# Cross attention and routed experts on one core: expert tiles moved into the last attention steps, from four lists

### What is the reference?

```python
# x, ctx: (32, 128, 256)
def layer(x, ctx):
    q = layernorm(x)                                  # k = v = ctx, 4 heads of 64
    ig, fg = gates(concat([q, ctx, ctx]))             # two small products
    cs = cumsum(log_sigmoid(fg), axis=2)
    log_D = where(ltr, cs - swap(cs), -inf) + swap(ig)
    D = exp(log_D - max(log_D))
    C = (q @ k.T) / 8 * D                             # per head
    norm = maximum(abs(sum(C)), exp(-max(log_D)))
    x = x + headnorm((C / (norm + 1e-6)) @ v) * scale
    f = layernorm(x).reshape(-1, 256)                 # 4096 tokens
    top_w, top_i = top_k(softmax(f @ router_w.T), 2)  # 8 experts, top 2
    h = gelu(f @ w1[e])                               # 256 -> 1024, exact gelu
    y = h @ w2[e]                                     # 1024 -> 256
    return x + sum over the two experts of top_w * y
```

### What does the change do?

The one list becomes four: after steps 3, 5, 7 and 9 a list is made, of 9, 16, 16 and 30 tiles, from the rows counted so far. The first three take only whole tiles, in order of experts, and the last takes what is left. Tiles of lists 1 to 3 are run in quarters between the parts of steps 4 to 9 (4, 5, 8, 8, 8 and 8 tiles), the last 30 afterwards. A tile's second product follows its first a whole tile later, the conversion of the experts is moved to five steps with up to two experts each, the transposes share one PSUM bank, the heads' values and the small products another, and the tiles' buffers lie in `wcv1` and in buffers of their own in place of attention's. ScalarE loads its table of functions twice a step from step 4 on, and issues some transfers.

```diff
-SPLIT = {e - 1: (e,) for e in range(NE)}
+SPLIT = {-1: (0,), 0: (1, 2), 1: (3, 4), 2: (5, 6), 3: (7,)}
+BEATS = {4: 4, 5: 5, 6: 8, 7: 8, 8: 8, 9: 8}
+STAGES = {3: (0, 9), 5: (9, 25), 7: (25, 41), 9: (41, TILES)}
+U = sum(BEATS.values())
...
-        T0, T1, K0, K1, D0, D1, UB, SB = bank
-        TB, KB, DB = [T0, T1], [K0, K1], [D0, D1]
-        VB = [UB, UB, K0, K1]
+        TB, K0, K1, H0, H1, Y0, Y1, SB = bank
+        KB, DB, HB, YB = [K0, K1], [H0, H1], [H0, H1], [Y0, Y1]
+        def v_bank(g, b):
+            return ([Y0, Y1] if g < min(BEATS) else [SB, SB])[b] if b < 2 else KB[b - 2]
...
+        def quarters(T, part, lo, hi):
+            n = 4 * BEATS.get(T, 0)
+            q0 = 4 * first_beat(T)
+            for q in range(q0 + n * lo // 32, q0 + n * hi // 32):
+                i = q // 4
+                part(q % 4, i, i % RING, i % OUT, i // RING)
...
+            def load_weights(i, k, it):          # SyncE
+                e = sp.value_load(tab[0:1, 0, i:i + 1], min_val=0, max_val=NE - 1)
+                need = sp.value_load(tab[0:1, 2, i:i + 1], min_val=0, max_val=1)
+                w_e = wsplit[bass.ds(e, 1)].rearrange("o p n -> (o p) n")
+                for half, s_free, s_loaded in ((0, s_h, s_wr1), (1, s_m2, s_wr2)):
+                    after(sp, s_free, 2 * (i - RING + 1))
+                    for part in range(PIECES):
+                        n = 2 * W1 // PIECES
+                        at_ = slice((half * PIECES + part) * n, (half * PIECES + part + 1) * n)
+                        sp.dma_start(wring[:, k, at_], w_e[:, at_], cond=need).then_inc(s_loaded[k], 16)
+            def load_tiles(T):
+                j0, j1 = STAGES[T]
+                listed = T - 1
+                sp.wait_ge(s_tab, 1 + sorted(STAGES).index(T))
+                if j0 == 0:
+                    for p in range(2):
+                        sp.wait_ge(s_wo[p], 16 * NE // 2)
+                    for i in range(RING):
+                        load_weights(i, i, 0)
+                for p in range(2):
+                    sp.wait_ge(s_sc[p], 16 * (2 * G * ((listed + 1 - p) // 2) + 1))
+                if j1 == TILES:
+                    sp.wait_ge(s_pad, 16 * NE)
+                for i in range(j0, j1):
+                    load_rows(i, i % RING, i // RING)
+                    if i >= RING:
+                        load_weights(i, i % RING, i // RING)
...
+            def part(s, i, k, o, it):            # TensorE
+                prev = (i - 1, (k - 1) % RING, (o - 1) % OUT, it - (k == 0))
+                if s == 0:
+                    hidden(i, k, it, 0)
+                    if not (isinstance(i, int) and i == TILES - 1):
+                        tile_turn(i + 1, (k + 1) % RING, it + (k + 1) // RING)
+                elif s == 1 and not (isinstance(i, int) and i == 0):
+                    output(*prev, 0)
+                elif s == 2:
+                    hidden(i, k, it, 1)
+                elif s == 3 and not (isinstance(i, int) and i == 0):
+                    output(*prev, 1)
...
+                quarters(T, part, 0, 1)          # TensorE's step from here
+                if t is not None:
                     values(t, 0)
+                quarters(T, part, 1, 3)
                 if n is not None:
                     cumsum(n)
+                quarters(T, part, 3, 5)
                 if t is not None:
                     values(t, 1)
+                quarters(T, part, 5, 6)
...
+                quarters(T, part, 23, 32)
...
             def step(T, k, n, t, m, l):          # ScalarE
+                if T in BEATS and first_beat(T) > 0 and (t is not None or l is not None):
+                    act.preload_act_table_set("natural_log_exp_and_others")
...
+                if T in BEATS:
+                    act.preload_act_table_set("gelu_and_others")
+                quarters(T, part, 0, 2)
...
+            def tile_list(T):                    # VectorE
+                j0, j1 = STAGES[T]
+                n = j1 - j0
+                last = j1 == TILES
+                q_b = cst[:, C_TILE:C_TILE + n]
+                dve.wait_ge(s_cnt, 1 + sorted(STAGES).index(T))
...
+                f = max(j0, RING)
+                if j0 == 0:
+                    link(dve.memset(idr[:, 0:RING], 1.0))
+                link(dve.tensor_tensor(idr[:, f:j1], etab[:, f:j1], etab[:, f - RING:j1 - RING], ALU.not_equal))
...
+            def add(i, o):                       # GpSimd
...
+                if not (isinstance(i, int) and i == 0):
+                    pool.wait_ge(s_oa, 16 * i)
+                    apart(pool, s_apart["pool"])
+                pool.indirect_dma_start(
+                    out=out[:, :], out_offset=bass.IndirectOffsetOnAxis(ap=dst[o][:, 0:1], axis=0),
+                    in_=yo[o], in_offset=None, compute_op=ALU.add).then_inc(s_oa, 16)
```

More of the change, by code:

```diff
@@ L192, in build @@
         wt = sb("wt", [P, NE])
-        le, lw = (t[:, :, :].rearrange("p a n -> p (a n)")[:, 0:TILES * NE].rearrange("p (i e) -> p i e", e=NE)
-                  for t in (dt_[0], ct[0]))
+        done = sb("done", [P, NE + 1])
+        dd33 = sb("dd33", [P, NE])
+        mc = sb("mc", [P, NE + 1])
+        taken = sb("taken", [P, NE])
+        LEN = max(j1 - j0 for j0, j1 in STAGES.values())
+        le, lw = (sb(f"tile_order{i}", [P, LEN, NE]) for i in range(2))
         idr = sb("idr", [P, TILES])
@@ L274, in build @@
         s_x1 = sem("x1_ready")
-        s_x1o = sem("x1_stored")
+        s_x1o = [sem(f"x1_stored{g}") for g in range(NG)]
         s_bn2 = sem("x1_stats")
@@ L333, in groups, with first_beat, rest, tile @@
                 step(t, *(group(t + i) for i in (2, 1, 0, -1, -2)))
[L335 to L342, removed]
+        def first_beat(T):
+            return sum(v for t, v in BEATS.items() if t < T)
+        def quarters(T, part, lo, hi):
[4 more added lines that the diff above has]
+                part(q % 4, i, i % RING, i % OUT, i // RING)
+        def rest(eng, part):
+            def tile(i, j, it):
+                for q in range(4):
+                    part(q, i, (U + j) % RING, (U + j) % OUT, it)
+            n = (TILES - 1 - U) // OUT
+            with eng.Fori(0, n) as r:
                 for j in range(OUT):
-                    tile(*spot(j, it))
-            for j in range(TILES % OUT):
-                tile(*spot(j, TILES // OUT))
+                    tile(U + OUT * r + j, j, (U + j) // RING + OUT // RING * r)
+            for i in range(U + OUT * n, TILES):
+                tile(i, i - U, i // RING)
         block = stack.enter_context(nc.Block())
@@ L399, in _ @@
             load_w(1)
[L401 to L415, removed]
             def load_rows(i, k, it):
@@ L434, in load_weights @@
                         n = 2 * W1 // PIECES
[L435 to L446, removed]
@@ new lines, in step @@
+            def step(T, k, n, t, m, l):
+                if k is not None and k > 1:
+                    if T < min(STAGES):
+                        load_k(k)
+                        load_c(k)
+                    if k + 1 < NG and T < min(STAGES) - 1:
+                        load_x(k + 1)
+                    if T == min(STAGES) - 1:
+                        for g in range(k + 1, NG):
+                            load_x(g)
+                for e in SPLIT.get(T - 1, ()):
+                    store_w(e)
+                    if e + 2 < NE:
+                        load_w(e + 2)
+                if l is not None and T <= min(STAGES):
+                    store_x1(l)
+                if T - 1 in STAGES:
+                    load_tiles(T - 1)
@@ L454, in _ @@
+            groups(step)
+            load_tiles(max(STAGES))
             sp.wait_ge(s_oa, 16 * TILES)
@@ L460, in _, with turn_bank @@
             pe.wait_ge(s_gws, 1)
+            turned = [None]
+            def turn_bank(*readers):
+                for r in turned[0] or ():
+                    after(pe, *r)
+                turned[0] = readers
+                return TB
             def turn(g, h):
@@ L563, in logits @@
                 pe.wait_ge(s_csb, min(g + 3, NG))
+                if g + 1 >= min(BEATS):
+                    pe.wait_ge(s_u, 4 * min(g + 1, NG - 1) + 2)
+                    pe.wait_ge(s_sq, 4 * min(g + 1, NG - 1) + 2)
+                after(pe, s_nc, sum(T < g + 2 for T in STAGES))
                 for b in range(G):
@@ L580, in ranks, with counts, tile_turn @@
                 mm.then_inc(s_rank, 1)
+            def counts(g):
+                pe.wait_ge(s_cum, g + 1)
+                pe.wait_ge(s_sa, g + 1)
+                pe.matmul(CN, ones_h, msk[(g + 1) % 2][:, 0, :], start=True, stop=True).then_inc(s_cnt, 1)
+            def tile_turn(i, k, it):
+                pe.wait_ge(s_xr[k], 16 * (it + 1))
+                if isinstance(i, int):
+                    o = turn_bank((s_xtc, i + 1))
+                else:
+                    pe.wait_ge(s_xtc, i)
+                    o = TB
+                for j in range(CK):
```

(212 more changed lines are left out.)

351 lines of the change are left out of this document (164 added, 187 removed).

### What does the profiler show before the change?

One profiled execution on the slowest core, in us unless ns is written; L12 is line 12 of the kernel. 1 busy time (PEld: TensorE's weight loads), 2 busy tenths in 40 slices (PEclk: granted clock), 3 DMA queues, 4 the chain that ended last, 5 costly groups with the idle time before them and its releaser, 6 DMA issues.

```text
span 724.2 us, 18331 instructions
## 1 busy us (share of the span) xinstructions
PE 617.9 (85%) x5871; PEld 501.8 (69%) x5879; DVE 402.5 (56%) x1118; ACT 299.1 (41%) x582; POOL 256.6 (35%) x192
## 2 busy tenths in 40 slices
PE   2799898998999631079999999999999999999992
PEld 2587686886886631068777787877777877777781
DVE  1447678687786755034555555545555555555551
ACT  2434615536344200024444444444444444444441
POOL 0213227567485467002223222232232331322332
PEclk9955757557565555579999999999999999999997
DMA  9685484774650524923763946735839449358332
GB/s 320 259 320 203 162 305 174 264 276 180 223 197 31 211 80 140 353 70 53 250 183 58 331 104 191 251 51 153 281 58 322 114 97 337 53 145 290 53 44 23
DMA packets 58964, 130.52 MB, mean 180 GB/s; under 512 B 6384, under 2 KB 38384, under 8 KB 57904
## 3 DMA queue, kind: packets, MB, share of 16 engines
q1 hardware_dynamic: 44384, 110.91, 42.8%
q0 software_dynamic: 13392, 18.10, 14.1%
q10 hardware_dynamic: 1152, 1.07, 0.4%
HBM read 188.49 MB, written 40.13 MB: 316 GB/s over the span
## 4 chain that ended last, share of the span: by engine, by line
PE 68%; issue 9%; DMA 6%; DVE 6%; ACT 5%; POOL 2%; SPq 2%; POOLq 0%; DVEq 0%; ACTq 0%
PE bank L664 15%; PE bank L650 9%; PE bank L652 9%; PE bank L651 8%; PE bank L666 8%; PE bank L485 6%; PE bank L542 6%; DMA out<-ct,dst 3%; PE bank L527 3%; PE bank L634 2%; PE bank L512 1%; ACT xn L695 1%; DMA xrow<-rows 1%; POOL rows L1282 1%; DMA out<-vt,dst 1%
## 5 line engine op out<-in xcount | busy, mean ns | idle before, releaser
L650 PE MATMUL bank<-dt,wring 128*128 128x128 f16 x1136 | 199.6, 220 | 2.9 <-DVE dt L1201 1.9
L652 PE MATMUL bank<-dt,wring 128*128 128x128 f16 x1136 | 199.8, 220 | 0.0
L651 PE MATMUL bank<-dt,wring 128*128 128x128 f16 x1136 | 199.7, 220 | 0.0
L664 PE MATMUL bank<-wring,ct 128*128 128x512 f16 x568 | 192.3, 379 | 0.8 <-DVE ct L1217 0.8
L1217 DVE TENSOR_TENSOR ct<-dt,ct 128x512 f16<-128x512 f32 x142 | 98.5, 693 | 141.0 <-PE bank L666 98.2
L814 ACT ACTIVATE dt<-bank 128x512 f32<-128x512 f32 x142 | 84.8, 597 | 216.8 <-PE bank L652 203.8
L666 PE MATMUL bank<-wring,ct 128*128 128x256 f16 x568 | 154.8, 273 | 0.0
L1318 POOL DMA_INDIRECT out<-ct,dst x48 | 77.0, 1604 | 215.6 <-DMA out<-ct,dst 79.8
L650 PEld LDWEIGHTS bank<-dt,wring 128*128 128x128 f16 x1136 | 111.7, 98 | 27.7 <-issue 16.2
L651 PEld LDWEIGHTS bank<-dt,wring 128*128 128x128 f16 x1136 | 111.8, 98 | 0.9
L652 PEld LDWEIGHTS bank<-dt,wring 128*128 128x128 f16 x1136 | 111.9, 98 | 0.0
(11 more groups left out here) (139 smaller groups left out, 830.4 us busy)
## 6 DMA issues: line engine op xcount, KB each, us to landing
wring<-wsplit SPq DMA_DIRECT2D x284, 512.0 KB
wring<-in_w SPq DMA_DIRECT2D x16, 1024.0 KB, 11.5
xrow<-rows SPq DMA_DIRECT2D x71, 130.0 KB
wsplit<-wring SPq DMA_DIRECT2D x4, 2048.0 KB, 7.9
wsplit<-wcv SPq DMA_DIRECT2D x4, 2048.0 KB
xa<-in_x SPq DMA_DIRECT2D x8, 512.0 KB, 8.0
kT<-in_ctx_t SPq DMA_DIRECT2D x8, 512.0 KB, 6.9
ctn<-in_ctx SPq DMA_DIRECT2D x8, 512.0 KB, 7.4
```

The source lines that it names most:

```text
L650: pe.matmul(o, hi, xT[k][:, c, :], start=(c == 0), stop=False)
L651: pe.matmul(o, hi, xT[k][:, CK + c, :], start=False, stop=False)
L652: mm = pe.matmul(o, lo, xT[k][:, c, :], start=False, stop=(c == CK - 1))
L664: pe.matmul(YP[k][:, 0:2 * D], gh[a][:, m4, :], wring[:, k, w:w + 2 * D], start=(a == 0 and m4 == 0), stop=False, skip_group_check=True)
```

### How fast was the old version?

| quantity | value |
|---|---|
| median of three runs | 728.14 us |
| profiled execution, time | 726.04 us |
| profiled execution, span | 724.2 us |
| TensorE busy (clock over the span 0.835) | 617.9 us, 85% |
| VectorE / ScalarE / GpSimd busy | 402.5 / 299.1 / 256.6 us |
| share of the 16 DMA engines: main queue, GpSimd's queue | 42.8%, 14.1% |
| HBM read / written | 188.49 / 40.13 MB |

### What happened to the run time?

Slower: a run takes 14.4% more time than it did.

The changed kernel took 829.4 us (median of ten runs, 825.17 to 840.39) against 726.37 us for the kernel before beside it: ratio 1.1438, 95% interval 1.1387 to 1.1489. It is 14% slower; 685 us had been forecast. The page of the profile after: span, busy time, the queue that carries the weights, the adds to the output.

The account below looks back on a forecast made before the run. Transfers were to become the bound in place of TensorE, with 65 loading tiles. The sum: 155 us to step 4, 95 for steps 4 and 5, 240 for steps 6 to 9, 180 for 30 tiles, 15 at the end: 685, range 640 to 740.

Parts of the forecast that it names:

- 95 us for steps 4 and 5 with nine tiles in them: Term for attention steps 4 and 5, run together with nine tiles: 95 us of the forecast time.
- The last 30 tiles: Term for the tiles left after attention and drain: 180 us for 30 tiles, 24 of them loading weights.
- a loading tile: Tile that loads 2.1 MB of weights: 6.5 to 7.5 us of transfers against 5.6 of TensorE.
- The strongest rival: Saturated transfers slow serial output adds to one in 10 us, TensorE starves at clock 0.50: about 755 us; chance 0.16.
- empty stretch before the first tile: Gap between attention and tile stage: the change takes some 65 us off the path.
- a later step 4: Term up to step 4: 155 us, since two experts are converted in each of three earlier steps.
- steps 6 to 9: Term for the last attention and drain steps: 240 us, 32 tiles at 7.0 plus 16 for attention transfers.
- at the end (22 against 15): Term for what follows the last tiles: 15 us.
- lift the clock beside attention: In the attention steps: tile matmuls may raise TensorE's granted clock, 0.60 before; no gain in us given.

### Why was the prediction wrong?

The main cause is the 40 added weight loads. Alone, in the kernel before with nothing changed but 64 loading tiles in place of 24, they gave 825.03 us, a ratio of 1.1348, where the whole change gave 829.4 us and 1.1438. With 64 loads no place of the tiles that was tried came under that: 825 us in one stage at the end, 836 in the two drain steps, 829 beside attention.

But the loads aren't the only cause. The changed kernel with 26 loads in place of 64 still took 797.12 us, so taking them out gives back only a third of the loss. The profiled executions show where. The first of the last 30 tiles begins at 540.3 us in the kernel before, at 596.2 in the changed one, and at 597.8 in the changed one with 26 loads: up to there a second limit is as slow as the loads. With the 64 loads put into the kernel before, and nothing moved, it begins at 591.8 us, so either limit alone puts it there, and the two costs overlap and don't add. Behind that tile the loads set the time.

Of the second limit, part is shown. Tiles mixed in quarters with attention cost about 30 us: at the same 26 loads the kernel took 797.12 us with them, 767.88 with the tiles in blocks behind each step's attention, and 762.65 with them kept out of the attention steps. One bank shared by all transposes cost 29 us when the kernel before got it alone (759.89 us, ratio 1.0395); what it costs in the changed kernel was not measured. The 762.65 us lie 29 us above the kernel before as well, but that isn't the bank alone: in that run the first tile begins 18.5 us earlier than in the kernel before, and the 71 tiles then take 49 us longer (441 in place of 392), for a reason that wasn't tried.

- **The step of the sum that failed most: 95 us for steps 4 and 5 with nine tiles in them.** They took 162.5 us (164.5 to 327), and 160.5 with 26 loads, so not for the loads. Nine tiles at the 5.6 us of the tile stage leave 45 of the 95 us for the two steps' attention, which alone took 58.6 us before the change: the forecast had tiles and attention partly cover each other. But attention already kept TensorE busy for about 26 us of a step of 28 to 30, at a granted clock of 0.61 to 0.66. The same two steps of the changed program without a tile, and with the shared bank, took 69.7 us, so nine tiles added 93 us, 10.3 each. Of these TensorE counts 54 as busy, 6 us a tile, so none of the tiles' work was hidden; for the other 38 it stood idle, 15.8 of them in one wait for the first tile's rows.
- **The last 30 tiles: 209 us where the sum had 180.** The forecast put a loading tile at 6.5 to 7.5 us, and that was right: with the 64 loads put into the kernel before, loading tiles took 7.0 us each. But the sum didn't use it: 24 tiles at 6.5 to 7.5 and six at 5.6 make 190 to 214 us. The chain that ended last there is one add to the output behind another, each landing in 6 to 8 us from 625 to 664 us. Six output buffers fill, VectorE waits 69.6 us for them, and the tiles come at 6.7 us. With every second add left out they come at 6.2, with 26 loads at 5.7. The Trainium skill's "DMA: Bandwidth & Descriptors", section "Issuing engines are not separate DMA queues", says that transfers of all issuing engines run on the same 16 DMA engines and interleave. The runs agree: the adds go out on GpSimd's queue and the weights on SyncE's, and with the 64 loads put into the kernel before the adds landed in 7.2 and 5.9 us (medians of two groups of buffers) in place of 3.8 and 4.0.
- **The strongest rival was right in part.** It had the serial adds go through at one in 10 us with the queues full, TensorE starve at a clock of 0.50, and 755 us; slower by over 2% had a chance of 0.16. The adds did become a chain, at 6 to 8 us each, but the clock in the last 30 tiles was 0.98, and the run without every second add puts only about half of what the loads cost there on them. It put the loss beside attention, where the loads cost little.
- **The shared bank had no term.** The diff showed one bank in place of two and a wait ahead of each group of transposes. In the kernel before it makes a step of 28 to 30 us one of 34. Its 29 us are about half of the empty stretch before the first tile that the change removes: 54 us (257 to 311), where the forecast had some 65.
- **The conversion moved forward** was in the sum as a later step 4 (155 us; 164.5 measured). Alone in the kernel before it put step 4 at 155.9 us, and the whole kernel at a ratio of 1.0124 (0.9981 to 1.0266): no cost that can be told from zero.
- **Step by step** the sum missed by 9.5 us up to step 4, 67.5 in steps 4 and 5, 29 in steps 6 to 9 (269 against 240), 29 in the last tiles (209 against 180) and 7 at the end (22 against 15), which makes up the 142 us between 685 and the span of 827.

What stays open: which of the engines' orders costs the 30 us that go when the quarters are put in blocks; what makes the tiles slower than before even when they are kept out of the attention steps and load as little as before (the order of a tile's two products, its buffers and the four lists all differ); what two banks would give the changed kernel; and how much of the adds' share is their bandwidth.

### What carries over to other kernels?

Where a list of work is cut into several, count the reloads that each cut adds, work out the price of a tile that loads, and use that price in every term of the sum. Look too for a serial chain that shares the queues with the loads: here the adds to the output slowed with them. Before work is put beside another stage, ask for TensorE's busy time in that stage: where it was nine tenths, as here, the tiles' work came on top, and only the idle stretch around the stage was to be won. A bank taken away shows as a wait ahead of every group that shares it; multiply it by the steps. And when taking a cause out gives back only a part of what putting it in cost, look for a second limit that is as slow.

### What did the runs show of the hardware that was not expected?

A granted clock of 1.00 can stand in a window of which the trace has no record of the clock. Steps 2 and 3 of the changed kernel read 0.70 and 0.55, and the same steps of the run with 26 loads read 1.00, with the same instructions but for one or two in the making of the first list, and took no less time:

```profile
94.80:129.60 34.80, 29.61 (x151) 24.35 (x151) 26.94 (x68) 17.16 (x31) 9.79 (x11) 0.70 0.79 288
129.60:164.50 34.90, 29.95 (x150) 25.00 (x150) 30.64 (x87) 17.05 (x31) 18.76 (x14) 0.55 0.72 259
```

```profile
95.00:131.60 36.60, 32.41 (x150) 26.25 (x149) 27.07 (x68) 17.04 (x31) 9.66 (x11) 1.00 0.75 277
131.60:168.50 36.90, 32.72 (x153) 26.51 (x152) 30.69 (x88) 17.12 (x31) 18.78 (x14) 1.00 0.69 246
```

The first record of the clock lies at 105.3 us in the trace of the changed kernel and at 178.4 us in that of the run with 26 loads. The matmuls show no full speed ahead of it. Those of the heads' values took 423 ns on average in step 3 of the changed kernel, and 422 ns in step 3 of the run with 26 loads; in step 7 of the changed kernel, where the clock has records and reads 0.90, they took 268 ns (their starts lie 0.213 us apart in the first two, 0.112 in the last, medians):

```profile
L594 PE MATMUL bank<-vt,ct 128*128 128x65 f32 x32 | 7.8, 423 | 0.0
```

```profile
L594 PE MATMUL bank<-vt,ct 128*128 128x65 f32 x32 | 7.8, 422 | 0.0
```

```profile
L594 PE MATMUL bank<-vt,ct 128*128 128x65 f32 x32 | 4.0, 268 | 0.0
```

So the 1.00 is no measure of those early steps. And the tiles did lift the clock beside attention, as the prediction hoped: it read 0.69 in the second half of step 4 and 0.79, 0.88 and 0.90 in steps 5 to 7, against 0.56 to 0.66 in steps 4 to 7 of the kernel before. The attention's own matmuls became shorter for it, and the steps longer all the same, by the tiles' work and the waits.
